# A two-layer graph kernel: packed inputs, M's weights loaded first, eps folded into the statistics, another order of work

**Trace summary.** How to read it: one execution, slowest core, us unless ns; L and a number is a source line. 1 busy time by engine, 2 the same in 40 slices (tenths; PEclk the granted TensorE clock), 3 DMA queues, 4 the chain that set the end, 5 groups by cost and what they waited for, 6 DMA issues and landing times.

```text
span 87.6 us, 2074 instructions; the slowest of 8 cores (84.1 to 87.6 us)
## 1 busy us (share of the span) xinstructions
PE 72.4 (83%) x685; PEld 63.9 (73%) x685; DVE 64.7 (74%) x268; ACT 50.4 (58%) x191; POOL 50.1 (57%) x92
## 2 busy tenths in 40 slices
PE   4389439999999999999999699999999999990000
PEld 1065228989999999899899689988999988770000
DVE  1010361409376899899799999998999999999960
ACT  0500103303622524599899898989999999850220
POOL 0000670480127833159409935799999689888870
PEclk9999965579999999999999999999999999999955
DMA  0888997950000000000000000000000000131113
GB/s 0 244 219 218 301 326 197 216 218 7 0 7 0 0 0 0 0 11 4 0 0 0 0 7 0 0 7 7 0 0 4 7 0 0 65 117 58 60 60 119
DMA packets 3758, 5.44 MB, mean 62 GB/s; under 512 B 418, under 2 KB 2340, under 8 KB 3748
## 3 DMA queue, kind: packets, MB, share of 16 engines
q1 hardware_dynamic: 3316, 4.79, 18.7%
q10 hardware_dynamic: 432, 0.52, 2.0%
HBM read 4.26 MB, written 1.05 MB: 61 GB/s over the span
## 4 chain that ended last, share of the span: by engine, by line
PE 46%; DVE 20%; POOL 16%; DMA 9%; issue 4%; SPq 1%; POOLq 1%; DVEq 0%
PE bank L723 23%; PE bank L713 9%; POOL rstd L343 9%; DMA xT_sb<-xT 9%; DVE bank L632 5%; PE bank L823 4%; PE bank L882 3%; DVE act L599 3%; POOL var_eps L340 3%; PE bank L874 3%; PE bank L833 2%; DVE xT_lo L490 2%; POOL offset L364 2%; DVE nmax L632 2%; DVE oT_lo L490 1%
## 5 line engine op out<-in xcount | busy, mean ns | idle before, releaser
L452 ACT ACTIVATE prob<-bank,nmax 128x128 f32<-128x128 f32 x64 | 23.1, 419 | 0.0
L376 POOL TENSOR_TENSOR prob<-prob,rinv 128x512 f32<-128x512 f32 x15 | 15.5, 1048 | 4.1 <-DVE rinv L638 4.1
L632 DVE CUSTOM_DVE_ANT_0 bank<-bank,mask_sb 128x128 f32<-128x128 f32 x64 | 16.3, 319 | 0.0
L452 ACT ACTIVATION_READ_ACCUMULATOR prob<-bank,nmax 128x1 f32 x64 | 16.3, 258 | 0.0
L343 POOL TENSOR_TENSOR rstd<-var_eps,mhalf_c 128x1 f32<-128x1 f32 (+1 forms) x20 | 12.3, 614 | 1.6
L632 DVE DVE_READ_ACCUMULATOR2_ANT nmax<- 128x1 f32 x64 | 8.9, 140 | 0.0
L882 PE MATMUL bank<-ident,prob 128*128 128x128 f32 x64 | 8.9, 277 | 0.0
L340 POOL TENSOR_TENSOR var_eps<-mean_var,eps_c 128x1 f32<-128x1 f32 (+1 forms) x20 | 4.0, 200 | 8.3 <-DVE mean_var L574 8.3
L882 PEld LDWEIGHTS bank<-ident,prob 128*128 128x128 f32 x64 | 7.0, 140 | 0.9 <-issue 0.4
L459 ACT COPY prob<-bank 128x512 f32<-128x512 f32 x12 | 7.1, 666 | 0.3 <-PE bank L882 0.3
L723 PE MATMUL bank<-x1T_hi,wqk_hi 128*128 128x256 f32 x32 | 6.9, 297 | 0.0
(11 more groups left out here) (112 smaller groups left out, 208.1 us busy)
## 6 DMA issues: line engine op xcount, KB each, us to landing
act<-x SPq DMA_DIRECT2D x4, 256.0 KB, 11.1
out<-act SPq DMA_DIRECT2D x8, 128.0 KB, 1.7
xT_sb<-xT SPq DMA_DIRECT2D x3, 256.0 KB, 7.8
wqkv_sb<-w_qkv SPq DMA_DIRECT2D x1, 768.0 KB, 10.3
wv0T_sb<-wv0T ACTq DMA_DIRECT2D x2, 128.0 KB, 4.4
xT_sb<-xT SPq DMA_DIRECT2D x2, 128.0 KB, 3.9
wq_sb<-wq SPq DMA_DIRECT2D x1, 256.0 KB, 5.1
wk_sb<-wk ACTq DMA_DIRECT2D x1, 256.0 KB, 7.0
```

What stands on the lines that cost most here:

```text
L376: nc.gpsimd.tensor_tensor(prob[p][:, r], prob[p][:, r], rinv[p][:, r].unsqueeze(2).to_broadcast([N, J, N]), ALU.mult).then_inc(prob_by_poo ...
L452: last = nc.scalar.activation(prob[p][:, r, j], bank[score_bank[p][r]][:, j * N:(j + 1) * N], ACT.Exp, bias=nmax[p][:, r, j:j + 1], scale= ...
L632: last = nc.vector.tensor_tensor_reduce(out=score, in0=score, in1=mask_sb[:], scale=1.0, scalar=LARGEST, op0=ALU.add, op1=ALU.min, accum_o ...
```

**Old kernel.**

- time, median of 3 runs: 89.22 us (88.91 to 89.61)
- the profiled execution: 89.38 us; span of its slowest core 87.6 us
- TensorE (PE) busy: 72.4 us, 83% of the span
- VectorE (DVE): 64.7 us, 74%
- ScalarE (ACT): 50.4 us, 58%
- GpSimd (POOL): 50.1 us, 57%
- chain that ended last: PE 46%, DVE 20%, POOL 16%, DMA 9%
- first slices of DMA, GB/s: 244, 219, 218, 301, 326

**Task.**

```python
def _layernorm(x, axis=-1, eps=1e-05):
    ...
    return (x - m) / jnp.sqrt(v + eps)
# layer 0
q = x @ Wq.T; k = x @ Wk.T; v = x @ Wv.T          # einsum 'bnd,ed->bne'
rel = adjacency.T[None, :, :] * jnp.einsum('bnd,bmd->bnm', q, k)
rel = rel / jnp.linalg.norm(rel, axis=2, keepdims=True)
x = _layernorm(x + jnp.einsum('bnm,bmd->bnd', rel, v))
# layer 1: 8 heads of 32, masked by the same adjacency
attn = softmax(where(mask == 0, -inf, (q @ k.T) * scale))
o = (attn @ v) @ w_proj + b_proj
ln = (o - mu) * rsqrt(var + LN_EPS) * ln_gamma + ln_beta
x = _layernorm(x + o + ln)
```

**Change tried.** The host packs all inputs of a core in one DRAM array, section after section in the order of use; the broadcast vectors are written out there. The two halves of `Wq|Wk` (256 KB each) are loaded first, one on each queue, then the halves of `xT` of pair 0, then those of `Wv`; before, `xT` of pair 0 and `Wv` went first. TensorE's list begins with seven warm-up matmuls on zeros instead of four, then M, two filling matmuls on zeros, `u` of pair 0, and only then `v0` of pair 0. `v0` of pair 1 goes behind `u` of pair 2. Each record of statistics has a third group with count 0 and a sum of squares of eps times 256, so that the aggregated variance already holds eps; the 20 additions on GpSimd and the six negations of the mean go. The rounding of M goes from GpSimd to VectorE, and some copies move between VectorE and ScalarE. The last normalisation of probabilities that VectorE did goes to GpSimd. PSUM banks and the lists of all engines are new.

```diff
-    WARM_UP = 4
+    WARM_UP = 7
+    FILL = 2
...
-            for c in range(C):
-                sp.dma_start(xT_sb[0][:, c], xT[0][:, c]).then_inc(xT0_loaded[c], DMA)
-            sp.dma_start(wq0_sb[:], wq0).then_inc(wqk0_loaded, DMA)
+            load(w0_sb[:, 0], "w0_0", wqk0_loaded[0])
+            load(xT_sb[0][:, 0], "xT0_0", xT0_loaded[0])
+            load(wv0T_sb[:, 0], "wv0T_0", wv0T_loaded[0])
             load_xT(1)
...
             def load_weights():
-                for c in range(C):
-                    scalar.dma_start(wv0T_sb[:, c], wv0T[:, c]).then_inc(wv0T_loaded[c], DMA)
-                scalar.dma_start(wk0_sb[:], wk0).then_inc(wqk0_loaded, DMA)
+                load(w0_sb[:, 1], "w0_1", wqk0_loaded[1])
+                load(xT_sb[0][:, 1], "xT0_1", xT0_loaded[1])
+                load(wv0T_sb[:, 1], "wv0T_1", wv0T_loaded[1])
...
+                third = stats_sb[:, :, :, :, 6:9].rearrange("n a b c k -> n (a b c) k")
+                nc.gpsimd.memset(third[:, :, 0:2], 0.0).then_inc(pool_consts, 1)
+                nc.gpsimd.memset(third[:, :, 2:3], EPS * D).then_inc(pool_consts, 1)
...
-                nc.gpsimd.tensor_tensor(var_eps[i][p][:, graphs], mean_var[i][p][:, graphs, 1], eps_c[:, graphs],
-                                        ALU.add).then_inc(var_eps_done, 1)
-                pool.wait_ge(var_eps_done, len(sums))
-                nc.gpsimd.tensor_tensor(rstd[i][p][:, graphs], var_eps[i][p][:, graphs], mhalf_c[:, graphs],
+                nc.gpsimd.tensor_tensor(rstd[i][p][:, graphs], mean_var[i][p][:, graphs, 1], mhalf_c[:, graphs],
                                         ALU.pow).then_inc(rstd_done_, 1)
...
-            warm_up(); values0_first(); make_m(0); make_m(1, (v0_first_taken[0], 1)); values0(1, (m_taken[0], 1))
-            project_u(0); project_u(1); relations(0); relations(1); transpose_relations(0)
...
+            warm_up(); make_m(0, 0); make_m(0, 1); make_m(1, 0); make_m(1, 1); fill(); project_u(0); values0(0)
+            relations(0); project_u(1); transpose_relations(0); layer0_out(0); relations(1)
+            project_u(2, (ssq_done, 1)); values0(1, (y0_done, 1)); transpose_relations(1); relations(2)
...
```

More of the change, by code:

```diff
@@ L18, in gnn_two_layer_kernel @@
     ACT = mybir.ActivationFunctionType
-    PAIRS, N, S, D = x.shape
+    PAIRS, N, S, D = out.shape
     C = D // 128
@@ L62, in gnn_two_layer_kernel @@
         minus_ones = sb("minus_ones", [128, N], f32r)
-        gamma_bc = sb("gamma_bc", [128, D])
-        beta_bc = sb("beta_bc", [128, D])
+        vectors = sb("vectors", [128, 2, D])
+        gamma_bc = vectors[:, 0]
+        beta_bc = vectors[:, 1]
         ident = sb("ident", [128, 128])
@@ L104, in gnn_two_layer_kernel @@
         og = v0_sb
-        stats = [sb_pairs(f"stats{i}", [N, S, 6]) for i in range(3)]
+        stats_sb = sb("stats_sb", [N, 3, PAIRS, S, 9])
+        stats = [[stats_sb[:, i, p] for p in range(PAIRS)] for i in range(3)]
         mean_var = [sb_pairs(f"mean_var{i}", [N, S, 2]) for i in range(3)]
-        var_eps = [sb_pairs(f"var_eps{i}", [N, S]) for i in range(3)]
         rstd = [sb_pairs(f"rstd{i}", [N, S]) for i in range(3)]
-        negated_mean = sb_pairs("negated_mean", [N, S])
         offset = sb_pairs("offset", [N, S])
@@ L138, in gnn_two_layer_kernel @@
-        VECTOR_NORMALISES = ((3, 0),)
+        v0_bank = (1, 2, 2, 3)
+        u_bank = (2, 3, 0, 0)
+        rel_bank = (2, 3, 0, 2)
+        relT_bank = (0, 3, 0, 2)
+        o0_bank = (2, 3, 1, 3)
+        x1T_bank = (2, 0, 0, 7)
+        q_bank = (2, 2, 1, 4)
+        k_bank = (1, 6, 4, 7)
+        v1_bank = (3, 3, 0, 5)
+        oT_bank = (2, 3, 0)
+        pr_bank = (4, 2, 6)
+        last_oT_bank = (5, 4)
+        last_pr_bank = (5, 4)
+        score_bank = ((1, 3, 4, 5), (6, 2, 5, 7), (1, 4, 2, 0), (1, 7, 5, 6))
@@ new lines, in gnn_two_layer_kernel @@
+        pT_bank = ((6, 6, 5, 3), (3, 4, 3, 2), (2, 5, 7, 5), (5, 4, 1, 4))
+        SCALAR_TAKES_PT = ((0, 3), (0, 0), (1, 1), (1, 0), (1, 3), (1, 2), (2, 1), (2, 0), (2, 2), (2, 3), (3,
+                           2), (3, 1), (3, 3), (3, 0))
+        VECTOR_TAKES_PT = ((0, 1), (0, 2))
+        POOL_NORMALISES = ((0, 3), (0, 1), (0, 2), (0, 0), (1, 0), (1, 1), (1, 3), (2, 1), (1, 2), (2, 0), (2,
+                           2), (2, 3), (3, 2), (3, 1), (3, 0), (3, 3))
+        VECTOR_NORMALISES = ()
@@ L236, in projected, with flat_rows, section @@
             return bank[last_pr_bank[s]][:, 0:D] if p == LAST else bank[pr_bank[p]][:, s * D:(s + 1) * D]
+        def flat_rows(t):
+            return t if len(t.shape) == 2 else t.rearrange("p a n -> p (a n)") if len(t.shape) == 3 else t.rearrange("p a b n -> p (a b n)")
+        def section(name):
+            start, rows, width = sections[name]
+            return packed[start:start + rows * width].rearrange("(p w) -> p w", p=rows)
         def flat(t):
@@ L247, in _, with load @@
         def _(sp):
-            def on_rows(v, rows):
-                return v.rearrange("(a n) -> a n", a=1).to_broadcast([rows, D])
+            def load(tile, name, loaded):
+                sp.dma_start(flat_rows(tile), section(name)).then_inc(loaded, DMA)
             def load_x(p):
-                sp.dma_start(act[p][:], x[p]).then_inc(x_loaded[p], DMA)
+                load(act[p][:], f"x{p}", x_loaded[p])
             def load_xT(p):
-                sp.dma_start(xT_sb[p][:], xT[p]).then_inc(xT_loaded[p], DMA)
-            for c in range(C):
-                sp.dma_start(xT_sb[0][:, c], xT[0][:, c]).then_inc(xT0_loaded[c], DMA)
-            sp.dma_start(wq0_sb[:], wq0).then_inc(wqk0_loaded, DMA)
+                load(xT_sb[p][:], f"xT{p}", xT_loaded[p])
+            load(w0_sb[:, 0], "w0_0", wqk0_loaded[0])
+            load(xT_sb[0][:, 0], "xT0_0", xT0_loaded[0])
+            load(wv0T_sb[:, 0], "wv0T_0", wv0T_loaded[0])
             load_xT(1)
+            load(adj_sb[:], "adj", adj_loaded)
             load_xT(2)
-            sp.dma_start(adj_sb[:], adj).then_inc(adj_loaded, DMA)
             load_x(0)
-            sp.dma_start(wqkv_sb[:], w_qkv).then_inc(wqkv_loaded, DMA)
+            load(wqkv_sb[:], "w_qkv", wqkv_loaded)
             load_xT(3)
             load_x(1)
-            sp.dma_start(gamma_bc[:], on_rows(gamma, 128)).then_inc(vectors_loaded, DMA)
-            sp.dma_start(beta_bc[:], on_rows(beta, 128)).then_inc(vectors_loaded, DMA)
+            load(vectors[:], "vectors", vectors_loaded)
             load_x(2)
-            sp.dma_start(wproj_sb[:], w_proj).then_inc(wproj_loaded, DMA)
-            sp.dma_start(bias_rows[:], on_rows(b_proj, 2)).then_inc(bias_loaded, DMA)
+            load(wproj_sb[:], "w_proj", wproj_loaded)
+            load(bias_rows[:], "bias", bias_loaded)
             load_x(3)
-            for p, s in ((0, 1), (0, 0), (1, 0), (1, 1), (2, 0), (2, 1), (3, 1), (3, 0)):
+            for p, s in ((0, 0), (0, 1), (1, 0), (1, 1), (2, 0), (2, 1), (3, 0), (3, 1)):
                 if p == LAST:
@@ new lines, in _ @@
+            split_xT_hi(3); relation_norm(1); split_xT_lo(3); relation_norm(2); x1_deviation(1); x1_deviation(2)
+            split_wv1_lo(); add_beta(0); add_beta(1); split_wp_lo(); relation_norm(3); normalise(0, 3); add_beta(2)
+            normalise(0, 1); x1_deviation(3); normalise(0, 2); normalise(0, 0); normalise(1, 0); normalise(1, 1)
+            normalise(1, 3); normalise(2, 1); normalise(1, 2); normalise(2, 0); normalise(2, 2); normalise(2, 3)
+            o_deviation(0, 0); o_deviation(0, 1); add_beta(3); normalise(3, 2); normalise(3, 1); y1_deviation(0, 0)
@@ L389, in _, with load @@
+            o_deviation(1, 0); o_deviation(1, 1); normalise(3, 0); normalise(3, 3); y1_deviation(1, 0)
+            y1_deviation(0, 1); o_deviation(2, 0); o_deviation(2, 1); y1_deviation(1, 1); y1_deviation(2, 0)
+            o_deviation(3, 0); y1_deviation(2, 1); o_deviation(3, 1); y1_deviation(3, 0); y1_deviation(3, 1)
         @block.scalar
         def _(scalar):
+            def load(tile, name, loaded):
+                scalar.dma_start(flat_rows(tile), section(name)).then_inc(loaded, DMA)
@@ L522, in split_wv0_hi, with split_m_hi @@
                 nc.vector.tensor_copy(wv0_hi[:], wv0T_sb[:]).then_inc(wv0_hi_done, 1)
+            def split_m_hi():
+                for a in range(C):
+                    dve.wait_ge(m_taken[a], 1)
+                nc.vector.tensor_copy(m_hi[:], m_sb[:]).then_inc(m_hi_done, 1)
             def split_m_lo():
@@ L567, in statistics0 @@
                 for s in range(S):
-                    last = nc.vector.bn_stats(stats[0][p][:, s], act[p][:, s])
+                    last = nc.vector.bn_stats(stats[0][p][:, s, 0:6], act[p][:, s])
                 last.then_inc(stats0_done, 1)
             def mean_variance0(p):
+                if p == 0:
+                    dve.wait_ge(ident_ready, 1)
                 dve.wait_ge(stats0_done, p + 1)
@@ L619, in take_queries, with take_keys @@
```

(161 more changed lines are left out.)

152 lines of the change are left out of this document (29 added, 123 removed).

**Predicted.** The front was taken as bound by a chain of loads, M, its copies and TensorE's list, the middle as saturated. Front 6.8 and end 1.5 gained, 1 lost to waits: 89.2 - 6.8 - 1.5 + 1 = 81.9 us, range 79.0 to 85.0.

**Effect.** Change in run time: -4.7%.

The changed kernel takes 85.13 us (median of 4 runs, 84.35 to 85.27); the kernel before, run beside it, 89.16 us. The ratio is 0.9525, 95% interval 0.9454 to 0.9595: it is faster, by 4.0 us where 7.3 were forecast.

The account below looks back on a forecast made before the run.

Parts of the forecast that it names:

- M first: Front: M's 512 KB loaded first, there at about 6 us; u of pair 1 starts 7.8 us earlier, 6.8 us gained.
- The wait of M's second half for VectorE's copy: Front, kernel before: M's second half waits until 12.41 us for a bank that VectorE empties late, behind a split.
- M is then done at about 7 us, u and v0 of pair 0 at about 10.3, all at full clock: Front, TensorE: these times follow seven warm-up matmuls lasting until about 4.5 us; u of pair 1 then starts at about 11.4.
- the remainder: Front: the remainder of the split for u of pair 1, made at about 11.4 us, when that u starts.
- what was still owed: Front: v0 of pair 1, 1.4 us, still to be done after u of pair 1 starts.
- done ahead: Front: relations of pair 0, 0.4 us, already done when u of pair 1 starts.
- The gain of the front: Front to end: 6.8 us, carried through because the middle has no slack to lose or win.
- The end: End: GpSimd's deviations lose some 4 us and take one more normalisation (1.0 us), VectorE close behind; 1.5 us counted.
- new waits in the middle: Middle: new waits may take 1 us back.
- The way to be wrong that was named: Front and middle: TensorE idles for splits, low clock costs 6 us, new lists lose 2 us; about 89.5 us.

**Why the forecast had the direction right and the size wrong.**

**The main cause.** Two small parts made the gain of 4.0 us (89.16 to 85.13 us, ratio 0.9525). With one bank number changed in the kernel before, so that M's second half waits for no copy on VectorE, the time was 86.94 us (ratio 0.9736). With that and eps folded into the statistics it was 85.20 us (ratio 0.9564, interval 0.9494 to 0.9634), which can't be told from the whole change. The packed array, the loads with M first, the warm-up and the new lists add up to nothing that these runs can measure in the time.

**The front: right place, wrong reason.** The forecast said that the projection u of pair 1, which is done with split operands, would start 7.8 us earlier because M's weights are loaded first. The wait of M's second half for VectorE's copy, which the forecast had named, was what mattered: the bank alone moved that start from 19.22 to 16.50 us on the slowest core. With v0 loaded and computed ahead of M again, and all else as changed, the time was 85.13 us, the same.

**The size: the step that failed is "M is then done at about 7 us, u and v0 of pair 0 at about 10.3, all at full clock".** From it came a start of u of pair 1 at 11.4 us. One core did start at 11.54, the slowest at 16.06, 4.7 us later than forecast. There M began at 6.74 us, 0.7 later than forecast, and the filling followed it at 10.31, 3.6 us later and not 1; the filling, the wait for M's copies, u and v0 took until 15.25, 4.9 us and not 3.3; relations of pair 0 took 0.81 more, where 1.1 had been left for the remainder. M, the largest of these terms, was mis-sized twice. An unsplit float32 matmul shows here as two records, so M is eight records: 1.89 us at the full rate, where the forecast's 1 us is about the 1.13 us of the four records of one half. And M did not run at the full rate after seven warm-up matmuls on every core: 3.78 us on the slowest is 0.47 us for a record, against 0.24. With 16 warm-up matmuls M took 1.89 to 1.99 us on all cores, with four 3.68 to 3.78. Net of what was still owed (1.43 us) and done ahead (0.89 us, priced at 0.4), the front gave 2.6 us and not 6.8.

The measured time lies at the upper edge of the forecast range, 79.0 to 85.0 us. That it came so near is luck as far as the front goes: M first, to which the forecast gave 6.8 us, moved the time by nothing that these runs can measure.

**The slowest core was not asked for.** M started at 4.14 us on one core and at 6.74 on another, because the weights land at different times, and M's rate differed too. The rest of the kernel took 67.3 to 67.4 us on each core, so the spread of 4.5 us in the front became the spread of the spans, 78.9 to 83.4 us. The median of the eight spans fell from 86.8 to 80.6 us, 6.2 us, the slowest by 4.2. M first helps the cores whose weights come early: over four executions each, the median span was 79.9 to 81.7 us with M first and 82.3 to 82.7 with v0 ahead of M, the slowest 82.6 to 83.5 and 83.2 to 84.3.

**The middle and the end: right in the main.** The gain of the front was carried through to the last store, as forecast. The end was forecast to give 1.5 us, less 1 us for new waits in the middle. On the slowest cores the end, from the last projection to the last store, fell from 8.8 to 6.6 us, and the stretch from u of pair 1 to the last projection took 60.7 us instead of 59.6, with 0.54 us more to do: 2.2 us gained, 0.6 lost. Folding eps, put beside the free bank, shortened the two together from 68.5 to 67.0 us in the old lists; without that bank it was not tried. Putting the additions back into the changed kernel cost 3.6 us there, more than twice what the fold gave the old lists: in the new lists VectorE stands closer behind GpSimd, and it waited 5.0 us for GpSimd's deviations with the additions, 1.2 with the fold, and 0.9 in the kernel before.

**The way to be wrong that was named.** It had TensorE waiting for splits in the new front, then 6 us of loss at the lower clock and 2 us of loss in the middle. That came true in part: M's extra 1.9 us on the slowest core, where TensorE had waited for the weights and not for splits, and 0.6 us in the middle.

**What to carry to other kernels.**

Before a reordering is credited, look for the one wait in the old order and take it away alone: here a PSUM bank number was over half of the gain. On eight cores price the front for the core whose first load lands last: M first made the median core about 1.7 us faster and the time no shorter. Count the records of a group before pricing it: an unsplit float32 matmul was two here.

**What the runs showed of the hardware that was not expected.**

- The clock column can't be read at the start of this kernel. It says 1.00 from 5 to 10 us of the changed kernel, while M's records take 0.47 us each, exactly twice the 0.24 us of the same shape later: the level was 1.2 GHz, not 2.4. The warm-up matmuls show it too, 512 columns in 0.43 us from start to start. The Trainium skill, "TensorE: Matmul & The Clock Gate", Part 1, says that the array is throttled by default and that activity releases it; these records agree.
- Equal loads land at unequal times on equal cores. The two 256 KB halves of M's weights landed 3.2 to 3.8 us after their issue on four cores and 5.0 to 6.2 us on the other four, and each pair of neighbours (0 and 1, 2 and 3, 4 and 5, 6 and 7) had one early and one late core. In the traces with four warm-up matmuls and with the additions of eps put back it was one of each pair again (3.2 to 3.7 us and 5.0 to 6.3), in part with other cores late. What decides which core is served first is not shown.
- The mean granted clock of six cores was 0.82 to 0.83 with 16 warm-up matmuls, and their spans were 87.3 to 88.4 us, where the two other cores had 81.2 and 81.5; from 16 to 60 us core 0 was granted 0.81. The Trainium skill, "TensorE: Matmul & The Clock Gate", Part 1, tells of a limiter at 13/16 of the clock (0.81) that sets in once three cores of a die run dense matmuls; the level agrees, the condition doesn't, since all eight cores of the changed kernel ran at 0.97 to 0.99 with TensorE 86% busy on the slowest. In every execution in which the clock went down, the cores that had it were whole pairs of neighbours, in one of them the cores 2 and 3 alone.
